# Nine final pieces normalized beside the last expert tiles instead of eight, none in the last two turns, and shifts two pieces behind the statistics

### What is the reference?

```python
def _layernorm(x, axis=-1, eps=1e-05):
    m = jnp.mean(x, axis=axis, keepdims=True)
    v = jnp.var(x, axis=axis, keepdims=True)
    return (x - m) / jnp.sqrt(v + eps)

# x: (4, 1024, 256)
x = _layernorm(x + _L0_attn_ref(x, ...), axis=-1)
x = _layernorm(x + _L0_ffn_ref(x, ...), axis=-1)   # 8 experts, top 2, hidden 512

# in _L0_ffn_ref, for each expert e:
h = jax.nn.relu(xs @ W1[e] + b1[e])
ye = h @ W2[e] + b2[e]
```

### What does the change do?

Statistics of pieces stood at turns 60, 61, 63, 64, 66, 67, 69, 70 (eight pieces); they now stand at 60, 61, 62, 63, 65, 66, 67, 68, 69 (nine). Steps that follow keep their distance: the reciprocal deviation one turn later, the shift three, the normalized rows four, as far as there are turns. Shifts inside the turns are then pieces 0 to 6 (before 0 to 5), outputs by ScalarE pieces 0 to 5 (before 0 to 4). SyncE stores seven pieces (before six) ahead of its wait for the last scatters. Behind the turns VectorE had the shifts 6 and 7, then from piece 8 on the statistics of a piece followed by the shift of the piece before it (none behind piece 8's), and shift 15 last; now it starts with the statistics of piece 9 at once, follows those of piece i with the shift of piece i - 2, and has shifts 14 and 15 at the end.

```diff
-EARLY = 8
+EARLY = 9
 LOADS_AT = [THIRD + 7 + 3 * i // 4 for i in range(OLD_PIECES)]
-STATS_AT = {THIRD + 5 + i + i // 2: i for i in range(EARLY)}
+STATS_AT = {THIRD + 5 + i + (i > 3): i for i in range(EARLY)}
 RSTDS_AT = {at + 1: i for at, i in STATS_AT.items() if at + 1 < MOE_TILES}
 SHIFTS_AT = {at + 3: i for at, i in STATS_AT.items() if at + 3 < MOE_TILES}
 OUT_AT = {at + 4: i for at, i in STATS_AT.items() if at + 4 < MOE_TILES}
-LAST_BEHIND = EARLY - 2
+LAST_BEHIND = 7
...
-                for i in range(len(SHIFTS_AT), EARLY):
-                    shift_of(i)
                 for i in range(EARLY, PIECES):
                     stats_of(i)
-                    if i > EARLY:
-                        shift_of(i - 1)
-                shift_of(PIECES - 1)
+                    shift_of(i - EARLY + len(SHIFTS_AT))
+                for i in range(PIECES - EARLY + len(SHIFTS_AT), PIECES):
+                    shift_of(i)
```

### What does the profiler show before the change?

One profiled execution on the slowest core, in us unless ns is written; L12 is line 12 of the kernel. 1 busy time (PEld: TensorE's weight loads), 2 busy tenths in 40 slices (PEclk: granted clock), 3 DMA queues, 4 the chain that ended last, 5 costly groups with the idle time before them and its releaser, 6 DMA issues.

```text
span 809.3 us, 18837 instructions
## 1 busy us (share of the span) xinstructions
PE 749.9 (93%) x5787; PEld 432.1 (53%) x5787; DVE 503.5 (62%) x1502; ACT 465.8 (58%) x881; POOL 280.1 (35%) x444
## 2 busy tenths in 40 slices
PE   6898999999999999999999889999999999999960
PEld 3323333433333433333443223889999999999950
DVE  2565565787765687765777897556663333334656
ACT  2768658558668657757666666343434344343444
POOL 2132132041356141266131276123554222222444
PEclk9999999999999999999999999999999999999995
DMA  6002800001013000013000013956889877768826
GB/s 166 1 2 70 295 1 2 1 1 28 14 40 132 1 1 16 19 41 104 9 2 1 1 53 105 322 171 190 270 270 287 258 247 205 222 208 277 275 94 234
DMA packets 61761, 93.89 MB, mean 116 GB/s; under 512 B 10272, under 2 KB 32640, under 8 KB 61536
## 3 DMA queue, kind: packets, MB, share of 16 engines
q1 hardware_dynamic: 53792, 73.74, 30.3%
q0 software_dynamic: 6480, 17.83, 5.8%
q10 hardware_dynamic: 1392, 1.12, 0.5%
HBM read 69.45 MB, written 23.22 MB: 115 GB/s over the span
## 4 chain that ended last, share of the span: by engine, by line
PE 80%; DVE 8%; ACT 5%; issue 4%; POOL 1%; DMA 1%; DVEq 0%; SPq 0%; POOLq 0%; ACTq 0%
PE scores L733 17%; PE scores L819 15%; PE scores L831 15%; PE acc L753 13%; ACT p_sb L867 4%; PE scores L665 4%; PE misc L682 3%; DVE p_sb L1160 2%; PE misc L670 2%; PE misc L659 2%; PE scores L806 2%; PE misc L639 1%; DVE fst L1343 1%; PE misc L634 1%; DVE p_sb L1339 1%
## 5 line engine op out<-in xcount | busy, mean ns | idle before, releaser
L867 ACT ACTIVATE p_sb<-scores 128x1024 f32<-128x1024 f32 (+3 forms) x384 | 295.4, 816 | 141.4 <-PE scores L733 141.3
L1160 DVE TENSOR_SCALAR p_sb<-p_sb 128x1024 f32<-128x1024 f32 (+3 forms) x384 | 228.5, 609 | 100.2 <-ACT p_sb L867 97.0
L1412 POOL TENSOR_SCALAR_AFFINE_SELECT p_sb<-p_sb 128x256 f32<-128x256 f32 x256 | 111.9, 450 | 293.8 <-DVE p_sb L1160 293.5
L733 PE MATMUL scores<-heads 32*128 32x512 f32 (+3 forms) x1536 | 178.8, 534 | 22.2 <-ACT p_sb L867 19.1
L753 PE MATMUL acc<-p_sb,v_aug 128*17 128x512 f32 (+3 forms) x1536 | 161.9, 494 | 0.2 <-POOL p_sb L1412 0.2
L968 ACT ACTIVATE x_t<-scores,b_t 128x128 f32<-128x128 f32 x284 | 81.1, 368 | 104.2 <-PE scores L819 103.6
L831 PE MATMUL scores<-w_sb,x_t 128*128 x568 | 134.2, 380 | 0.0
L1458 POOL DMA_INDIRECT expert_out_scratch<-x_in,dest x71 | 69.4, 977 | 177.8 <-DVE dest L1321 110.8
L733 PEld LDWEIGHTS scores<-heads 32*128 32x128 f32 x1536 | 62.1, 183 | 102.0 <-ACT p_sb L867 66.5
L831 PEld LDWEIGHTS scores<-w_sb,x_t 128*128 128x128 f32 x568 | 102.6, 191 | 11.0
L1328 DVE TENSOR_TENSOR x_t<-scores,b_sb 128x256 f32<-128x256 f32 x71 | 30.1, 424 | 125.1 <-PE scores L831 121.4
(11 more groups left out here) (178 smaller groups left out, 707.5 us busy)
## 6 DMA issues: line engine op xcount, KB each, us to landing
w_sb<-in_L_ffn_W_dram SPq DMA_DIRECT2D x32, 512.0 KB, 5.1
heads<-in_L_ffn_W_dram SPq DMA_DIRECT2D x23, 512.0 KB, 5.0
v_aug<-in_L_ffn_W_dram SPq DMA_DIRECT2D x12, 512.0 KB, 4.1
z<-in_L_ffn_W_dram SPq DMA_DIRECT2D x12, 512.0 KB
kr<-expert_in_scratch SPq DMA_DIRECT2D x36, 130.0 KB, 2.9
latent<-expert_in_scratch SPq DMA_DIRECT2D x35, 130.0 KB, 3.0
p_sb<-expert_out_scratch SPq DMA_DIRECT2D x16, 256.0 KB, 3.9
out_dram<-p_sb SPq DMA_DIRECT2D x16, 256.0 KB
```

The costliest lines, as they stand in the source:

```text
L733: mm = nc.tensor.matmul(scores[:, SCORES_AT[b, u + j // 2] % S_SLOTS, j % 2, o:CHUNK], heads[rows, g % 2, 1, kt * P:(kt + 1) * P], heads[r ...
L867: nc.scalar.activation(p_sb[:, u % P_SLOTS, :, o:CHUNK], scores[:, SCORES_AT[b, u] % S_SLOTS, :, o:CHUNK], ACT.Exp, scale=SCALE).then_inc( ...
L1160: nc.vector.tensor_scalar(pp, pp, EXP_LO, EXP_HI, ALU.max, ALU.min).then_inc(s_clip, 1)
L1412: nc.gpsimd.affine_select(out=pp, in_=pp, compare_op=ALU.is_ge, fill=0.0, base=0, pattern=[[0, 2], [1, P]], channel_multiplier=-1).then_in ...
```

### How fast was the old version?

| what | value |
|---|---|
| time, median of 3 | 810.73 us (810.26 to 812.12) |
| the profiled execution's own time | 811.02 us |
| its span | 809.3 us |
| granted TensorE clock, mean share of full | 0.984 |
| busy: PE / DVE / ACT / POOL | 749.9 / 503.5 / 465.8 / 280.1 us |
| chain that ended last, by engine | PE 80%, DVE 8%, ACT 5%, issue 4% |
| second halves of pieces 12 to 15, DMA issue to landing, min / median / max | 3.1 / 4.6 / 5.7 us |

### Faster or slower?

Run time stayed within half a per cent, down by 0.36%.

The changed kernel takes 808.22 us against 811.49 us for the kernel before (medians of 20 runs each, 806.5 to 811.28 and 809.9 to 812.81). The ratio is 0.9964, with a 95% interval of 0.9954 to 0.9974: 2.9 us faster, between 2.1 and 3.7. (The ratio is an estimate of its own, so the plain difference of the medians, 3.3 us, need not equal it.) Ratios leave out slow executions; the only one here is of the run with the order of the shifts alone, at 968.25 us and a granted clock of 0.746.

The account below looks back on a forecast made before the run. VectorE was taken to bound the kernel behind TensorE's last matmul; 3.9 us gained at the statistics' end less 0.8 us given back in the tail made 3.1 us, so 807.6 us, between 806.2 and 809.1.

Parts of the forecast that it names:

- VectorE bounds the kernel before behind TensorE's last matmul: Behind the tiles, kernel before: VectorE waits until about 788.5 us, then takes eight pieces in a row, 1.92 us each.
- a new wait of 1 to 3 us for piece 12's load: Behind the tiles: VectorE finishes pieces 9 to 11 at about 790.3 us; piece 12 lands at 791.5 to 793.
- the last scatter and the loads go out 0.8 us earlier: Last tile: without statistics in turn 70, bias add at about 783.6 us; piece 12's first load at 788.0, not 788.84.
- that delay of VectorE: Last turns: five turns with statistics, 3.92 us on VectorE against about 3.74 on TensorE, leave VectorE some 1.3 us late.
- the statistics end 3.9 us earlier: Behind the tiles: VectorE ends its statistics at about 800.0 us instead of 803.94, 3.9 us gained.
- the forecast's 788.0: Behind the last scatter: time in us of piece 12's first load, before at 788.84.
- the 3.1 to 4.6 us reckoned with: Piece 12's load: time from its second issue to landing, putting the landing at 791.5 to 793 us.
- the late shifts give 0.8 us back in the tail: After the last statistics: ScalarE has pieces 13 to 15 left, not 14 and 15; piece 15 starts some 0.8 us later.
- three pieces at 1.1 us each: Tail: ScalarE does pieces 13, 14 and 15 in a row at 1.1 us each, where only 14 and 15 were left.
- the denser turns might stall TensorE: Tiles: delayed VectorE stalls TensorE, last scatter 2 us later, stores slow the loads; about 812.5 us; slower given 0.03.

### Why was the prediction right?

The forecast was 807.6 us, 3.1 us faster; measured are 808.2 us and 2.9 us (ratio 0.9964, 0.9954 to 0.9974). The main cause of the measured outcome: the change takes about 6.2 us out of what VectorE does and waits for behind the last expert tile (it starts 4.3 us earlier against TensorE's end, and has one piece of 1.9 us less), and 3.4 us of that comes back as waits for the loads of the first pieces that depend on the last tile (2.85 and 0.54 us). With those loads taken from rows stored long before, so that they needn't wait for the last scatter, the changed kernel went on to a ratio of 0.9931 (0.9917 to 0.9944) to the kernel before, while the same edit on the kernel before didn't move it (1.0008, 0.9996 to 1.0021).

- **That VectorE bounds the kernel before behind TensorE's last matmul** was right. It waited 3.05 us for a reciprocal deviation and then took eight pieces without waiting for a load; loading the last four pieces 6 us earlier changed nothing there.
- **That a new wait of 1 to 3 us for piece 12's load takes back a part** was right, and decided the size: 2.85 us in the trace. Four more statistics instructions, put in front of that wait, cost no time (0.9944, 0.9925 to 0.9964).
- **That the last scatter and the loads go out 0.8 us earlier** is the step that failed: in the trace of the changed kernel the load of piece 12 went out 0.57 us later against TensorE's end (7.10 us behind it, before 6.53). In two other traces with the new turns (one with the old order of the shifts, one with four more statistics instructions behind the tiles) it went out 0.39 and 0.11 us earlier, so "later" is one trace's word, but the 0.8 us came about in none. VectorE did what was forecast, with the last bias add 1.08 us earlier against TensorE's end. But five turns with statistics in a row put the bias add of tile 69 off by 1.00 us and its scatter by 1.01 us (1.56 us behind TensorE's end, before 0.55); the prediction put that delay of VectorE at some 1.3 us (its own 3.92 and 3.74 us a turn give 0.9 over five turns) and didn't follow it to GpSimd. GpSimd then had the reciprocal deviation of piece 8 (786.05 to 787.17) in its program ahead of the last scatter, whose rows were ready at 785.41. The kernel before had such a step in the same place, but it was over by 784.96, ahead of the rows. With the step put behind the scatter, the scatter started 1.27 us earlier against TensorE's end than in the changed kernel's trace, 0.8 to 0.9 us earlier than in three other traces that kept the step ahead, and the span ended 1.06 us earlier than in the changed kernel's; the timed ratio, 0.9942 (0.9917 to 0.9968), is too wide to say that it shows in the time.
- **That the statistics end 3.9 us earlier** was too much by 1 us: 2.92 us. About half of it is that piece 12 started later than reckoned: its load went out 1.4 us later than the forecast's 788.0, set against TensorE's end, but landed 3.07 us after its second issue, just under the 3.1 to 4.6 us reckoned with, so that piece 12 started some 0.5 us late. The other half is the wait of 0.54 us for piece 13's load, which the forecast put at nothing.
- **That the late shifts give 0.8 us back in the tail** was too much as well. From the end of the last statistics to the end of the span it took 5.60 us, before 5.36: 0.24 us given back. ScalarE ended its last piece 0.51 us later after the statistics (3.13 us against 2.62; its six activations in a row took 3.06 us, where three pieces at 1.1 us each were reckoned), and the last store took 0.27 us less in this trace. The two misses go opposite ways and in part cancel: 2.92 - 0.24 = 2.68 us by the traces, where 3.9 - 0.8 = 3.1 us were forecast. That the total came so close to the 2.9 us timed is partly luck.
- **That the denser turns might stall TensorE** did not come about: its matmuls follow each other at 3.73 us a tile in both traces, though VectorE was the late one at each of the last four bias adds.

What the prediction added up as one sum is not a sum of two parts. The order of the shifts alone, with eight pieces at their old turns, gave 0.9958 (0.9935 to 0.9982), and the new turns alone, with the old order, 0.9966 (0.9947 to 0.9986). Each alone brings as much as both, as far as the intervals tell, and in the traces each ended 3.24 us earlier against TensorE's end than the kernel before, since each brings VectorE to piece 12 about when its load lands: 10.54 us behind TensorE's end with the order alone, without a wait, 9.57 us with the turns alone, after a wait of 0.46 us, and 10.55 us with both, after one of 2.85 us.

From its second issue to the end of the wait, piece 12's load (two halves of 256 KB) took 793.94 - 790.87 = 3.07 us in the changed kernel, and 3.45 us from its first issue at 790.49. The Trainium skill, "DMA: Bandwidth & Descriptors", section "Anatomy of one DMA", fits the time of one DMA as about 2.0 us fixed plus its bytes over 436 GB/s; an estimate from it for both halves together (524 KB) is 3.2 us, and the trace's 3.07 and 3.45 us lie on either side of it, although the page's fit is for DMAs issued by GpSimd and these are SyncE's. No run here splits the time into a fixed part and one that goes with the bytes. The last tile's rows were ready at 785.41 and VectorE started on piece 12 8.5 us later; 1.95 us of that passed before the scatter started, 2.96 us with the scatter until it landed, and the 3.45 us with the load.

### What carries over to other kernels?

When work is taken off the engine that sets the end, look for what it will wait for next, with the issue time and the landing time of the loads it needs: here 6.2 us were taken out and 2.9 came through, and the order of the shifts alone would have brought the same as far as the intervals tell (0.9958, 0.9935 to 0.9982). On an engine that runs in program order, put the instruction that starts the last long chain (here the last scatter, to which four loads are tied) ahead of small steps that nobody waits for yet; here that started the scatter about 1 us earlier in the traces, and whether it shows in the time is open. And to learn which of two limits holds, run the same edit that frees one of them on both kernels: where it gains in one and not in the other, the limit has moved.

### What did the runs show of the hardware?

GpSimd's small steps became longer when they began while VectorE ran an add of two SBUF inputs. Timeline of the changed kernel behind the tiles (start, duration, engine, line, operation, and in brackets the idle time before it and what ended it):

```profile
789.14 0.69 DVE L1339 TENSOR_TENSOR p_sb<-p_sb,z 128x512 f32<-128x512 f32 x1
...
789.30 1.11 POOL L1469 TENSOR_TENSOR frs<-frs,fexpo 128x2 f32<-128x2 f32 x1
...
796.37 0.71 POOL L1469 TENSOR_TENSOR frs<-frs,fexpo 128x2 f32<-128x2 f32 x1
796.42 0.69 DVE L1339 TENSOR_TENSOR p_sb<-p_sb,attn 128x512 f32<-128x512 f32 x1 [0.54 <-DMA attn<-expert_out_scratch]
...
798.31 0.69 DVE L1339 TENSOR_TENSOR p_sb<-p_sb,attn 128x512 f32<-128x512 f32 x1
...
798.48 0.59 POOL L1466 TENSOR_SCALAR frs<-fmv 128x2 f32<-128x2 f32 x1 [1.41 <-DVE fmv L1347]
```

The same two GpSimd instructions took 0.72 and 0.24 us at 786.45 and 786.05, most of which was beside other VectorE instructions. The Trainium skill, "SBUF — State Buffer", section "SBUF: two separate sides", has GpSimd and VectorE share a pair of ports that is locked for a whole instruction, also between a VectorE operation with two SBUF inputs and a GpSimd operation that reads SBUF. The rows agree for GpSimd: both of the longer ones began while an add was running, and ended 0.58 and 0.07 us after it. The eight traces of this case, from 765 us on, have it so throughout: of L1466's small step (0.24 us otherwise), the 35 that began 0.09 to 0.41 us into an add all ended 0.07 to 0.09 us after the add's end, however long that made them (0.36 to 0.68 us), and of L1469's, the six that began 0.01 to 0.17 us into one all ended 0.56 to 0.58 us after it. The other way round they don't: the add at 796.42 us began 0.05 us after such a GpSimd step (796.37, 0.71 us) and took its usual 0.69 us, so these rows don't show VectorE held up. The last scatter of the changed kernel, which started 0.12 us into such an add, took 1.52 us, and 0.96 to 1.07 us in the other traces. The add alone doesn't explain that: in the run with four more statistics instructions the last scatter started 0.03 us into such an add (785.10 against 785.07) and took 1.07 us. The cause stays open.

Time to landing differed between traces for the same loads: with the last scatter put ahead of the reciprocal deviation, the loads of the last pieces were issued 1.8 us earlier against TensorE's end, and the slowest took 6.5 us to land instead of 5.6, and the span's end gained 1.06 us of the 1.85 us that the first of those pieces had gained. That is not a rule of early issue: with the new turns but the old order of the shifts they were issued 1.0 us earlier than in the changed kernel and the slowest took 5.6 us, and issued 6.8 us earlier, without the wait for the scatters, 5.8 us. Whether the stores behind the loads have a share in it was not tried.
